# Position stage: one store for every sixteen query rows instead of every eight, ring of four double slots instead of eight slots

## The diff under test

Two steps share one slot, a slot is stored once both have been added, and there are four slots in place of eight. The ring takes as much memory as before. Every store carries 1 MB in place of 512 KB, 8 KB of each partition in one run of DRAM, and there are half as many. VectorE waits for a free slot at every second step.

```diff
-    SLOTS = 8
+    SLOTS = 4
+    PAIR = 2
+    STORES = STEPS // PAIR
...
-        z = [sb(f"z{i}", [P, QS, P]) for i in range(SLOTS)]
+        z = [sb(f"z{i}", [P, PAIR * QS, P]) for i in range(SLOTS)]
...
-                    for step in range(STEPS):
-                        sp.wait_ge(q_added, m * STEPS + step + 1)
-                        first = t * P + step * QS
-                        sp.dma_start(scratch["z"][first // ZQ][:, kt, first % ZQ:first % ZQ + QS, :],
-                                     z[step % SLOTS][:, :, :]).then_inc(z_out[step % SLOTS], 16)
+                    for i in range(STORES):
+                        sp.wait_ge(q_added, m * STEPS + (i + 1) * PAIR)
+                        first = t * P + i * PAIR * QS
+                        sp.dma_start(scratch["z"][first // ZQ][:, kt, first % ZQ:first % ZQ + PAIR * QS, :],
+                                     z[i % SLOTS][:, :, :]).then_inc(z_out[i % SLOTS], 16)
...
-                        wait_count(dve, z_out[step % SLOTS], (m * (STEPS // SLOTS) + step // SLOTS) * 16)
+                        i, part = step // PAIR, step % PAIR
+                        if part == 0:
+                            wait_count(dve, z_out[i % SLOTS], (m * (STORES // SLOTS) + i // SLOTS) * 16)
                         dve.wait_ge(q_terms, m * STEPS + step + 1)
                         of = units[:, step] if m % 2 == 0 else units[:, :, step]
-                        nc.vector.tensor_tensor(z[step % SLOTS].rearrange("p q (c k) -> p q c k", k=QS),
+                        nc.vector.tensor_tensor(z[i % SLOTS][:, part * QS:(part + 1) * QS].rearrange("p q (c k) -> p q c k", k=QS),
```

More of the change, by code:

```diff
@@ L437, in _ @@
                 for i in range(SLOTS):
-                    sp.wait_ge(z_out[i], BLOCKS * (STEPS // SLOTS) * 16)
+                    sp.wait_ge(z_out[i], BLOCKS * (STORES // SLOTS) * 16)
             @block.tensor
```

## What the kernel has to compute

```python
q = (hidden_states @ Wq.T + bq).reshape(B, S, HEADS, HEAD_DIM)
k = (hidden_states @ Wk.T + bk).reshape(B, S, HEADS, HEAD_DIM)
scores = jnp.einsum('bqhd,bkhd->bhqk', q, k) / math.sqrt(HEAD_DIM)
pos_emb = dist_emb[MAX_POS - 1 + pos_q[:, None] - pos_q[None, :]]
scores = scores + jnp.einsum('bqhd,qkd->bhqk', q, pos_emb)
scores = scores + jnp.einsum('bkhd,qkd->bhqk', k, pos_emb)
```

## Baseline

| | |
|---|---|
| time, median of 3 (lowest to highest) | 5152.75 us (5152.21 to 5157.74) |
| profiled execution: its time, its span | 5150.87 us, 5149.2 us |
| position stage in the trace | from about 0.4 ms to 2.0 ms |
| TensorE, VectorE, ScalarE busy over the span | 88%, 70%, 59% |
| `z` add on VectorE (L512) | 928 of 128x1024, mean 1224 ns |
| stores of `z` | 928 of 512 KB; 4 KB of each partition in one run of DRAM |
| a store of `z` between 500 and 1900 us, issue to landing | 2.6 least, 6.5 median, 15.4 us longest |
| DRAM written, read | 629.93 MB, 736.03 MB |

### Its profile

How to read it: one execution, slowest core, us unless ns; L and a number is a source line. 1 busy time by engine, 2 the same in 40 slices (tenths; PEclk the granted TensorE clock), 3 DMA queues, 4 the chain that set the end, 5 groups by cost and what they waited for, 6 DMA issues and landing times. The chain is left out here.

```text
span 5149.2 us, 125969 instructions
## 1 busy us (share of the span) xinstructions
PE 4541.3 (88%) x46208; PEld 3557.0 (69%) x46208; DVE 3592.5 (70%) x6044; ACT 3030.9 (59%) x3872; POOL 363.8 (7%) x563
## 2 busy tenths in 40 slices
PE   6758988998889987999999999999999986888774
PEld 4448888998888885666666666666666654555553
DVE  4436776776767666888888888888888863344433
ACT  3435665665566554777777777777777751222221
POOL 0000000000000000000000000000000001132343
PEclk9868887887888787999999999999999988999987
DMA  8999999999999999999999999999999985344455
GB/s 198 225 238 373 378 370 367 376 370 364 366 361 372 381 365 285 251 252 246 250 248 246 249 243 255 243 252 244 254 243 255 243 235 172 102 140 143 141 169 175
DMA packets 1533032, 1369.70 MB, mean 266 GB/s; under 512 B 287232, under 2 KB 1365632, under 8 KB 1525056
## 3 DMA queue, kind: packets, MB, share of 16 engines
q1 hardware_dynamic: 1507072, 1223.89, 77.6%
q10 hardware_dynamic: 12288, 100.69, 6.2%
q0 software_dynamic: 13440, 41.96, 2.5%
HBM read 736.03 MB, written 629.93 MB: 265 GB/s over the span
## 5 line engine op out<-in xcount | busy, mean ns | idle before, releaser
L512 DVE TENSOR_TENSOR z<-q_ps,units 128x1024 f32<-128x1024 f32 x928 | 1128.3, 1224 | 540.6 <-PE q_ps L451 373.0
L785 DVE CUSTOM_DVE_ANT_0 scores<-qk_ps,a_z 128x1024 f32<-128x1024 f32 x1024 | 1254.2, 1225 | 264.0 <-PE qk_ps L658 249.0
L483 ACT ACTIVATE units<-k_ps 128x1024 f32<-128x1024 f32 x928 | 966.5, 1056 | 684.8 <-PE k_ps L465 397.4
L744 ACT ACTIVATE probs<-scores,minus_max 128x1024 f32<-128x1024 f32 x1024 | 1171.8, 1144 | 49.4 <-DVE minus_max L785 49.4
L684 PE MATMUL pt_ps<-a_ident,probs 128*128 128x128 f32 x8192 | 1103.0, 278 | 1.2 <-ACT probs_t L751 0.6
L465 PE MATMUL k_ps<-rising,keys 96*128 96x128 bf16 x7424 | 864.2, 273 | 177.9 <-ACT units L483 136.3
L684 PEld LDWEIGHTS pt_ps<-a_ident,probs 128*128 128x128 f32 x8192 | 893.0, 141 | 158.5 <-issue 154.1
L465 PEld LDWEIGHTS k_ps<-rising,keys 96*128 96x128 bf16 x7424 | 783.6, 193 | 190.7 <-ACT units L483 148.2
L451 PE MATMUL q_ps<-falling,queries 96*128 96x128 bf16 x7424 | 864.5, 272 | 48.4 <-DVE z L512 48.0
L451 PEld LDWEIGHTS q_ps<-falling,queries 96*128 96x128 bf16 x7424 | 782.8, 193 | 61.4 <-DVE z L512 58.9
L751 ACT ACTIVATE probs_t<-pt_ps 128x512 f32<-128x512 f32 x1024 | 608.7, 594 | 338.3 <-PE pt_ps L684 338.3
(11 more groups left out here) (115 smaller groups left out, 3042.9 us busy)
## 6 DMA issues: line engine op xcount, KB each, us to landing
z_all<-z SPq DMA_DIRECT2D x928, 512.0 KB, 6.5
a_z<-z_all SPq DMA_DIRECT2D x640, 512.0 KB, 4.4
keys<-k_tiles_all ACTq DMA_DIRECT2D x312, 256.0 KB, 6.5
a_z<-z_all SPq DMA_DIRECT2D x128, 448.0 KB, 6.3
a_z<-z_all SPq DMA_DIRECT2D x128, 384.0 KB, 5.5
a_z<-z_all SPq DMA_DIRECT2D x128, 320.0 KB, 4.2
q_rows<-q_rows_all SPq DMA_DIRECT2D x768, 32.0 KB, 3.0
k_rows<-k_rows_all SPq DMA_DIRECT2D x768, 32.0 KB, 3.4
```

What stands on the lines that cost most here:

```text
L483: nc.scalar.activation(to, k_ps[step % 2].rearrange("p a c -> p (a c)").rearrange("p (k r q) -> p r q k", q=QS, r=STEPS), ACT.Copy).then_i ...
L512: nc.vector.tensor_tensor(z[step % SLOTS].rearrange("p q (c k) -> p q c k", k=QS), q_ps[step % 2].rearrange("p a (q c k) -> p (a q) c k", ...
L744: nc.scalar.activation(probs[t % 2][:, :], scores[t % GT][:, :], ACT.Exp, scale=-1.0, bias=minus_max[:, t % GT:t % GT + 1]).then_inc(exp_d ...
L785: nc.vector.tensor_tensor_reduce(out=scores[t % GT][:, :], in0=qk_ps[t % 2][:, :, :].rearrange("p a k -> p (a k)"), in1=z[t][:, :], scale= ...
```

## Measured

Run time stayed within half a per cent, up by 0.34%.

The changed kernel took 5171.0 us (median of 6, 5168.05 to 5175.68), the kernel before 5155.06 us (median of 6, 5145.27 to 5159.67). The ratio is 1.0034, with a 95% interval from 1.0021 to 1.0047: slower by a third of a per cent.

The account below looks back on a forecast made before the run. TensorE was taken to pace the position stage, with the DMA engines right behind. About -10 us for relieved DMA engines and +17 us for the tighter ring gave +7 us, 5160 us; 8 times in 10 between 5125 and 5215 us.

Parts of the forecast that it names:

- The side and the stage: Change acts in the position stage alone; slower by over 0.2% given 0.40, within 0.2% 0.26, faster 0.34.
- TensorE sets the pace and the DMA engines run close behind: Position stage: TensorE busy 406 of 450 us, DMA engines right behind at 373 GB/s, share 0.99.
- More waits for stores, 30 to 40 us in place of 23: Position stage: slack before a slot is needed falls from 12.7 to 11.0 us, so more stores come late.
- Those waits taken as time lost, +17 us: Position stage: the tighter ring of store slots was put into the sum as +17 us.
- TensorE's two buffers take part of it back: Position stage: TensorE's two buffers recover part of the added store waits; no size given.
- That longer store packets might slow the loads and with them ScalarE: Position stage: store packets as long as the loads' may slow those loads and ScalarE; no size given.
- Relieved DMA engines, -10 us: Position stage: fewer packets and longer runs free 2 to 4% of the DMA engines; up to 20 us, about -10 summed.
- A higher clock after a pause takes part of it back: Position stage: TensorE's higher clock after a pause recovers part of the added store waits; no size given.

Follow-up runs that it names:

- ten single slots: The kernel before with ten single slots in place of eight, 512 KB stores each issued after its own step: 5139.85 us against 5153.41, ratio 0.9970.
- five double slots: The changed kernel with five double slots in place of four, stores still 1 MB: 5152.05 us against 5152.02 for the kernel before, ratio 0.9996.

## Looking back

### Why the prediction was right, and which of its steps missed

The prediction said 5160 us, slower, and the kernel took 5171.0 us (5155.06 us before). The side and the stage were right; both steps that had a price in its sum, -10 us and +17 us, missed.

The main cause of the outcome: the first half of each pair of steps is held back and goes out together with the second. With every pair stored as two DMAs of 512 KB on the same four double slots, the kernel took 5174.65 us (1.0041 of the time before) when both were issued after the second step, and 5158.66 us (1.0015) when each went out at its own step: 0.26% for the half held back. The second cause is that a slot comes free only by pairs: that alone gave 1.0015, and seven single slots in place of eight gave 1.0014. The changed kernel, with one 1 MB store after the second step, has both and gave 1.0034. The run length of 8 KB did nothing that can be measured: the intervals of 1.0034 with it and 1.0041 without overlap.

On the path this shows where ScalarE issues key and query loads. While it issues them it can't copy the key terms, and TensorE stands. In the profiled executions TensorE's idle time before the position matmuls grew by 12.7 us, all of it before those that wait for ScalarE's copies (136.3 to 149.0 us). Sorted by time, the idle time at the load issues grew from 156.4 to 171.2 us. A group of six loads took 5.42 us to issue in place of 5.16 (0.26 us longer, 95% interval 0.09 to 0.43, one execution of each). In the two kernels with split stores the same place is plainer: at the end of a block six loads took 5.35 us with both stores together and 4.21 us apart, and TensorE's wait for the copies was 166.7 and 132.8 us. That the same thing works in the kernel with 1 MB stores is argued from its like moment of issue and from the wait that grew; no run there changed that moment alone.

- TensorE sets the pace and the DMA engines run close behind: right. In all seven kernels the stage moved with TensorE's idle and busy time.
- More waits for stores, 30 to 40 us in place of 23: right, 40.9 us in place of 23.2 between 400 and 2000 us.
- Those waits taken as time lost, +17 us: this step failed. The sum took the upper end, 40 less 23, in full, though the text beside it said that TensorE's two buffers take part of it back. They took nearly all: the waits grew by 17.7 us, TensorE's idle time before the query matmuls, which wait for VectorE, by 1.4 us. Split stores issued at their own steps had 54.1 us of such waits and took 5158.66 us; issued together they had 23.3 us and took 5174.65 us.
- That longer store packets might slow the loads and with them ScalarE: named as a possibility, without a price, though its place was the largest idle term. The loads did land later, 7.3 in place of 6.4 us. But with two stores of 4 KB packets issued together they landed in 6.6 us, and the kernel was as slow; and in no profile did TensorE wait for keys or queries to land in this stage. What cost was the issue, not the landing.
- Relieved DMA engines, -10 us: failed. Queue 1 moved its bytes in 67,855 packets in place of 126,698, and their share of the engines' time fell from 77.5% to 75.5%, but most of that is the slower pace: per MB the packets took 2.55 us of all 16 engines' time before and 2.53 us after, 1% less, where 2 to 4% were hoped for. Waits for stores rose. The Trainium skill, "DMA: Bandwidth & Descriptors", in the section "Bandwidth", gives a rule from loads issued by GpSimd: batch DMAs to at least 1 MiB for 75% of peak or more. These runs don't bear it out for stores in a stage that TensorE paces: with stores of 512 KB all queues moved 369 GB/s between 500 and 1900 us, with stores of 1 MB 363.
- A higher clock after a pause takes part of it back: failed. TensorE was idle for longer and its granted clock was lower, 0.898 over the kernel (mean of 6) against 0.900 (27 executions of the kernel before). In the trace before, the clock was 0.71 in the 20 us after each of TensorE's 24 pauses of over 3 us and 0.94 in the next 20 us, 0.82 over both, the same as between 400 and 1930 us as a whole: nothing was given back.
- What the clock took, the prediction had not in its sum. In the two profiled executions the same matmuls took 11.1 us more, but their clocks were 0.903 and 0.897, further apart than the means. Among the 27 executions of the kernel before, a clock higher by 0.001 went with 1.8 us less. By that, as an estimate, the clock is some 4 of the 16 us that the change cost; the relation is loose, and in the 11 executions of the kernel before that ran beside the ten single slots it can't be seen. Why the clock differs is open. With five double slots it was higher than in either, 0.904 in 11 executions, and those matmuls took 1723.4 us, 5.3 us less than before. By the same estimate that is 6 to 7 us, so that this kernel's return to the old time (5152.05 us) is in part the clock, not the ring; TensorE was still idle for 6.2 us longer. No run here set the clock apart from the ring, so the figures for pairs and ring above hold what the clock did as well.

The two steps that were off, store waits that hardly reached TensorE and load issues that did without a price, stood in for each other. That the time came out slower, as forecast, and within 11 us is luck to that extent; the range, 5125 to 5215 us, was wide enough for either.

### What to carry to other kernels

A wait that grew is a cost only where the engine that sets the pace grows idle too: check that engine's idle and busy sum before a store wait is put down as lost time. In a stage where DMA engines are already busy, as here, send each piece when it is ready; pieces held back to make a larger transfer shorten the ring by a step and go out in bunches, beside the issues of another engine. Memory for two more steps of ring was worth 0.3% here to single stores (eight to ten slots), and the paired ones needed it only to be where single stores already were.

### What the runs showed of the hardware

The time that one engine needs to issue its DMAs depends on how another engine's are spaced. Six loads of 256 KB on ScalarE's queue at the end of a block took a mean of 4.21 us to issue while SyncE's 512 KB stores went out one by one, and 5.35 us when they went out two at once, with the same bytes and the same run length (over all groups of six, 5.16 and 5.66 us). SyncE's own issue of such a store took a mean of 345 ns one by one and 456 ns two at once. The Trainium skill, "DMA: Bandwidth & Descriptors", in the section "Issuing engines are not separate DMA queues", calls the time to initiate a DMA usually small beside the transfer. One issue took 0.86 us (5.16 us for six) and a load landed in 6.4, which agrees; but six in a row took about as long as one landing, and it was the issues that TensorE waited behind.

Landing times follow the stores of the other queue: the key loads landed in 7.3 and 7.4 us in the two kernels whose stores carry 1 MB in 8 KB packets, and in 6.4 to 6.6 us in the five whose stores carry 512 KB in 4 KB packets. Two such stores issued at once left them at 6.6 us. The same page, in the section "Queues, rings and completion order", has each DMA engine take turns between queues packet by packet; the trace agrees, as loads land later beside stores with longer packets.
